# Tile plan of a mixture of experts moved into the stage before it, with earlier weight loads and an earlier send

**Trace summary.** One profiled execution on the slowest core, in us unless ns is written; L12 is line 12 of the kernel. 1 busy time (PEld: TensorE's weight loads), 2 busy tenths in 40 slices (PEclk: granted clock), 3 DMA queues, 4 the chain that ended last, 5 costly groups with the idle time before them and its releaser, 6 DMA issues. The chain is left out here.

```text
span 1810.3 us, 43116 instructions
## 1 busy us (share of the span) xinstructions
PE 1551.2 (86%) x13362; PEld 1241.6 (69%) x13363; DVE 919.8 (51%) x2820; ACT 765.7 (42%) x1490; POOL 720.9 (40%) x1082
## 2 busy tenths in 40 slices
PE   8678998999466569999999789899999940999999
PEld 5468987998355447777777655565555520899998
DVE  3780133023268825554555647777777752333333
ACT  7575300610064333332333056576667630444443
POOL 0351400310054467766667222555555662111111
PEclk9558999999775589999999989999999975999999
DMA  6331398169786521111111000111111114333333
GB/s 168 106 101 46 100 239 233 68 178 246 220 246 182 151 74 52 51 46 44 46 48 36 1 13 25 36 42 41 40 40 40 40 45 159 94 103 101 104 102 94
DMA packets 178100, 171.98 MB, mean 95 GB/s; under 512 B 34359, under 2 KB 164137, under 8 KB 176454
## 3 DMA queue, kind: packets, MB, share of 16 engines
q1 hardware_dynamic: 162422, 136.96, 26.8%
q0 software_dynamic: 15552, 33.33, 6.0%
HBM read 117.27 MB, written 52.93 MB: 94 GB/s over the span
## 5 line engine op out<-in xcount | busy, mean ns | idle before, releaser
L895 POOL DMA_INDIRECT xs_f<-xn_dram,rows x240 | 228.3, 951 | 113.7 <-issue 67.8
L1830 ACT ACTIVATE hid_i<-p_ui,b1e 128x256 f32<-128x256 f32 x280 | 117.3, 470 | 205.1 <-PE p_ui L1783 203.3
L1515 DVE TENSOR_TENSOR probs_g<-p_sc,decay 126x1008 f32<-126x1008 f32 x128 | 153.6, 1200 | 63.2 <-PE p_sc L1287 62.1
L476 PE MATMUL p_c<-x_buf,toep 126*126 126x128 f32 x768 | 158.7, 289 | 21.6 <-DMA toep<-filt_dram 17.4
L529 DVE TENSOR_TENSOR x_buf<-p_c,x_buf 126x512 f32<-126x512 f32 x64 | 44.2, 691 | 210.5 <-PE p_c L477 210.5
L477 PE MATMUL p_c<-x_buf,toep 126*126 126x128 f32 x768 | 149.0, 276 | 0.0
L1471 POOL DMA_INDIRECT xs_dram<-xs,idx x128 | 128.9, 1007 | 49.2 <-issue 46.6
L492 ACT ACTIVATE x_buf<-p_p 126x512 f32<-126x512 f32 x128 | 79.0, 617 | 150.0 <-PE p_p L455 150.0
L1020 ACT ACTIVATE hid<-p,b 128x512 f32<-128x512 f32 x128 | 88.0, 687 | 126.7 <-PE p L951 125.7
L1794 PE MATMUL p_yi<-w,hid_i 128*128 x1120 | 138.3, 277 | 0.4 <-issue 0.2
L476 PEld LDWEIGHTS p_c<-x_buf,toep 126*126 126x126 f32 x768 | 116.3, 191 | 31.8 <-issue 13.5
(11 more groups left out here) (233 smaller groups left out, 3059.9 us busy)
## 6 DMA issues: line engine op xcount, KB each, us to landing
toep<-filt_dram SPq DMA_DIRECT2D x192, 248.1 KB
xs_i<-xs_dram SPq DMA_DIRECT2D x70, 128.0 KB, 2.0
h_i<-h_dram SPq DMA_DIRECT2D x70, 128.0 KB, 2.0
out<-res SPq DMA_DIRECT2D x70, 128.0 KB, 1.7
h_dram<-ht SPq DMA_DIRECT2D x32, 252.0 KB
att_dram<-x_buf POOLq DMA_DIRECT2D x4, 2016.0 KB, 10.8
h<-h_dram SPq DMA_DIRECT2D x16, 504.0 KB
att<-att_dram SPq DMA_DIRECT2D x64, 126.0 KB
```

The source lines that it names most:

```text
L476: pe.matmul(to, near, x[:, o, :, p, ch * B:(ch + 1) * B], start=True, stop=False)
L895: pool.indirect_dma_start(xs[:, c % 2, b, :], None, xn_dram[:, :], bass.IndirectOffsetOnAxis(ap=rows[:, p, b * EP + c:b * EP + c + 1], axi ...
L1515: dve.tensor_tensor(probs[:, n % 2, :, :].rearrange("t (r p) x -> t r (p x)", p=2), p_s[0:HALF, :, 0:2 * HALF], decay[:, :, :].rearrange(" ...
L1830: m = act.activation(hid[:, u, c, :], p_u[u][c // 2][:, c % 2 * RB:(c % 2 + 1) * RB], ACT.Relu, bias=b1e[:, u, c:c + 1])
```

**Old kernel.**

| what | value |
|---|---|
| median of 3 runs | 1816.23 us (1810.03 to 1820.14) |
| the profiled execution, its own time | 1812.06 us |
| its span in the profile | 1810.3 us |
| TensorE busy | 1551.2 us (86%) |
| VectorE busy | 919.8 us (51%) |
| ScalarE busy | 765.7 us (42%) |
| GpSimd busy | 720.9 us (40%) |

**Task.**

```python
q = (x @ wq.T + bq); k = (x @ wk.T + bk); v = (x @ wv.T + bv)      # 8 heads of 16
scores = einsum('bihd,bjhd->bhij', q, k) / sqrt(D) * decay          # causal
h = h + silu(x @ wg.T + bg) * einsum('bhij,bjhd->bihd', scores, v)
xf = layernorm(h).reshape(-1, 128)
probs = softmax(xf @ Wg + bg)
pmax, routes = max(probs), argmax(probs)
xs = xf * pmax[:, None]
for e in range(8):
    y = relu(xs @ W1[e] + b1[e]) @ W2[e] + b2[e]                     # 128 -> 512 -> 128
    out_tok = where((routes == e)[:, None], y, out_tok)
h = h + out_tok[argsort(routes)]
```

**Change tried.** The planning moves to the end of the retention's block. It holds tile number t on partition t (70 partitions x 8 experts), so that a tile's number is a scalar of its partition; three transposes on TensorE and one copy bring the three columns back to one partition. The weights, the constants and two of the zero blocks are loaded or written at the start of the retention's queue; the zero rows behind the regions follow the last places. The send of a group has a lag of six turns in place of seven and stands behind `rows` in the list. `plan_tiles` is gone.

```diff
 @block.sync
 def _(sp):
+    sp.dma_start(kk[:, :], d["kk"]).then_inc(plan_in, 16)
+    sp.dma_start(number[:, :], bass.AP(d["number"].tensor, 0, [[0, NK], [1, E]])).then_inc(plan_in, 16)
+    w1, b1, w2, b2 = weights1
+    for name, to in (("w1_1", w1), ("b1_1", b1), ("w2_1", w2)):
+        sp.dma_start(to, d[name]).then_inc(weights_in, 16)
+    sp.dma_start(b2, bass.AP(d["b2_1"].tensor, 0, [[0, 128], [1, E * F]])).then_inc(weights_in, 16)
+    sp.wait_ge(zero_set, 1)
+    sp.dma_start(zero_rows(h3_dram[TOK:TOK + RB, :]), zeros[:, :]).then_inc(zero_out, 16)
+    sp.dma_start(zero_rows(xs_dram[DUMMY_IN:DUMMY_IN + RB, :]), zeros[:, :]).then_inc(zero_out, 16)
...
     staggered(sp, RX, ((0, store),))
+    sp.wait_ge(ends_ready, 1)
+    for e in range(E):
+        row = sp.value_load(vi[0:1, 0, e:e + 1], min_val=e * REG, max_val=e * REG + TOK)
+        sp.dma_start(zero_rows(xs_dram[bass.ds(row, RB), :]), zeros[:, :]).then_inc(zero_out, 16)
     for u in range(2):
         sp.wait_ge(h3_out[u], 16 * (NQ // 2))
+    sp.wait_ge(zero_out, 16 * (E + 2))
+    sp.wait_ge(weights_in, 64)
...
+    pe.wait_ge(plan_ready, 1)
+    for r in range(3):
+        m = pe.transpose(p_r[0:1, r * NK:(r + 1) * NK], tf[:, r:r + 1], ident[0:NK, 0:NK])
+    m.then_inc(plan_t, 1)
...
 @block.gpsimd
 def _(pool):
+    pool.memset(zeros[:, :], 0.0).then_inc(zero_set, 1)
...
-    staggered(pool, RX, ((1, decay_q), (3, rstd), (7, send), (5, rows)), HEAD)
+    staggered(pool, RX, ((1, decay_q), (3, rstd), (5, rows), (6, send)), HEAD)
...
     dve.wait_ge(idx_done, NQ // 2)
-    dve.tensor_copy(base[:, :], cum[:, :, Q2])
+    dve.tensor_copy(vi[0:1, 0, :], cum[0:1, :, Q2]).then_inc(ends_ready, 1)
+    dve.wait_ge(plan_in, 32)
+    count, tiles, off, first, last, unit = (v[:, r, :] for r in range(6))
+    region, at = base[0:NK, :], kk[:, 0:1]
+    ch = Chain(dve, plan_step)
+    ch.link(dve.tensor_tensor(count, cum[0:NK, :, Q2], region, ALU.subtract))
...
+    dve.tensor_scalar(a[:, :], last, at, None, ALU.is_gt)
+    ch.link(dve.tensor_scalar(ind[:, :], first, at, None, ALU.is_le))
+    dve.tensor_scalar(first, first, at, -float(RB), ALU.subtract, ALU.mult)
+    ch.link(dve.tensor_tensor(ind[:, :], ind[:, :], a[:, :], ALU.mult))
...
+    ch.link(dve.tensor_reduce(tf[:, :], val[:, :, :], AX.X, ALU.add))
...
+    m.then_inc(plan_ready, 1)
+    dve.wait_ge(plan_t, 1)
+    dve.tensor_copy(tab[:, :, :], p_r[0:1, 0:3 * NK].rearrange("o (r t) -> o r t", r=3))
...
-    ch.link(dve.tensor_tensor(a[:, :, :], kk[:, :, :], wide(last), ALU.is_lt))
-    ch.link(dve.tensor_tensor(ind[:, :, :], kk[:, :, :], wide(first), ALU.is_ge))
...
-    ch.link(dve.tensor_copy(tab[:, :, :], tf[:, :, :]))
...
-        retain_and_route(nc, k, ident, small, h, norm_h, kept, base, xs_dram, h3_dram)
...
-        plan_tiles(nc, k, d, base, tab, xs_dram, h3_dram, weights1)
+        retain_and_route(nc, k, d, ident, small, h, norm_h, kept, base, xs_dram, h3_dram, weights1, tab)
```

More of the change, by code:

```diff
@@ L1103, in _, with retain_and_route @@
             add(STEPS - 1)
-def retain_and_route(nc, k, ident, small, h, norm_h, kept, base, xs_dram, h3_dram):
+def retain_and_route(nc, k, d, ident, small, h, norm_h, kept, base, xs_dram, h3_dram, weights1, tab):
     ctx = ExitStack()
@@ L1165, in retain_and_route @@
         idx = k.sb(ctx, "idx", [HALF, RX, QT], I32)
+        zeros = k.sb(ctx, "zeros", [128, RB // 128 * F])
+        kk = k.sb(ctx, "kk", [NK, 1])
+        number = k.sb(ctx, "number", [NK, E])
+        v = k.sb(ctx, "v_h", [NK, 6, E])
+        vi = k.sb(ctx, "vi_h", [NK, 3, E], I32)
+        a = k.sb(ctx, "a_h", [NK, E])
+        ind = k.sb(ctx, "ind", [NK, E])
+        val = k.sb(ctx, "val", [NK, 3, E])
+        tf = k.sb(ctx, "tf", [NK, 3])
         p_s = ctx.enter_context(nc.psum_tensor("p_sc", [128, PAIRS, 512], FP32))
@@ L1215, in retain_and_route @@
         sent = [k.sem(f"sent{w}") for w in range(RX)]
+        zero_set = k.sem("zero_set")
+        zero_out = k.sem("zero_out")
+        plan_in = k.sem("plan_in")
+        weights_in = k.sem("weights_in")
+        ends_ready = k.sem("ends_ready")
+        plan_step = k.sem("plan_step")
+        plan_ready = k.sem("plan_ready")
+        plan_t = k.sem("plan_t")
         block = ctx.enter_context(nc.Block())
@@ L1219, in tokens, with zero_rows @@
             return slice((2 * b + half) * HALF, (2 * b + half + 1) * HALF)
+        def zero_rows(ap):
+            return ap.rearrange("(p r) f -> p (r f)", p=128)
         @block.sync
         def _(sp):
+            sp.dma_start(kk[:, :], d["kk"]).then_inc(plan_in, 16)
[7 more added lines that the diff above has]
+            sp.dma_start(zero_rows(xs_dram[DUMMY_IN:DUMMY_IN + RB, :]), zeros[:, :]).then_inc(zero_out, 16)
             def store(q, w, i):
@@ L1650, in _ @@
+            dve.tensor_copy(vi[0:1, 0, :], cum[0:1, :, Q2]).then_inc(ends_ready, 1)
[3 more added lines that the diff above has]
+            ch = Chain(dve, plan_step)
+            dve.memset(unit, 1.0)
+            ch.link(dve.tensor_tensor(count, cum[0:NK, :, Q2], region, ALU.subtract))
             ch.link(dve.tensor_scalar(tiles, count, float(RB - 1), None, ALU.add))
@@ L1652, in _ @@
             ch.link(dve.tensor_scalar(vi[:, 2, :], vi[:, 1, :], RB.bit_length() - 1, None, ALU.logical_shift_right))
+            dve.tensor_tensor_scan(off, unit, count, 0.0, ALU.mult, ALU.add)
             ch.link(dve.tensor_copy(tiles, vi[:, 2, :]))
-            ch.link(dve.tensor_tensor_scan(off, ones, count, 0.0, ALU.mult, ALU.add))
-            ch.link(dve.tensor_tensor(off, off, count, ALU.subtract))
-            ch.link(dve.tensor_tensor_scan(last, ones, tiles, 0.0, ALU.mult, ALU.add))
+            dve.tensor_tensor(off, off, count, ALU.subtract)
@@ L1658, in _ @@
+            ch.link(dve.tensor_tensor_scan(last, unit, tiles, 0.0, ALU.mult, ALU.add))
             ch.link(dve.tensor_tensor(first, last, tiles, ALU.subtract))
-            def wide(r):
-                return r.unsqueeze(1).to_broadcast([1, NK, E])
-            ch.link(dve.tensor_tensor(a[:, :, :], kk[:, :, :], wide(last), ALU.is_lt))
-            ch.link(dve.tensor_tensor(ind[:, :, :], kk[:, :, :], wide(first), ALU.is_ge))
-            ch.link(dve.tensor_tensor(ind[:, :, :], ind[:, :, :], a[:, :, :], ALU.mult))
@@ L1666, in _ @@
[L1666 to L1674, removed]
@@ L1675, in _ @@
-            ch.link(dve.tensor_tensor(a[:, :, :], ind[:, :, :], wide(number), ALU.mult))
-            ch.link(dve.tensor_reduce(tf[:, 2, :], a[:, :, :], AX.X, ALU.add))
-            ch.link(dve.tensor_copy(tab[:, :, :], tf[:, :, :]))
+            dve.tensor_scalar(a[:, :], last, at, None, ALU.is_gt)
+            ch.link(dve.tensor_scalar(ind[:, :], first, at, None, ALU.is_le))
+            dve.tensor_scalar(first, first, at, -float(RB), ALU.subtract, ALU.mult)
+            ch.link(dve.tensor_tensor(ind[:, :], ind[:, :], a[:, :], ALU.mult))
@@ new lines, in _ @@
+            for r, start in enumerate((region, off)):
+                m = dve.tensor_tensor(val[:, r, :], first, start, ALU.add)
+            ch.link(m)
+            for r, none in enumerate((DUMMY_IN, DUMMY_OUT)):
+                m = dve.tensor_scalar(val[:, r, :], val[:, r, :], -float(none), None, ALU.add)
+            ch.link(m)
+            for r in range(2):
+                dve.tensor_tensor(val[:, r, :], val[:, r, :], ind[:, :], ALU.mult)
+            ch.link(dve.tensor_tensor(val[:, 2, :], number[:, :], ind[:, :], ALU.mult))
@@ L1680, in mixture1 @@
+            ch.link(dve.tensor_reduce(tf[:, :], val[:, :, :], AX.X, ALU.add))
+            for r, none in enumerate((DUMMY_IN, DUMMY_OUT)):
+                m = dve.tensor_scalar(tf[:, r:r + 1], tf[:, r:r + 1], float(none), None, ALU.add)
+            m.then_inc(plan_ready, 1)
+            dve.wait_ge(plan_t, 1)
+            dve.tensor_copy(tab[:, :, :], p_r[0:1, 0:3 * NK].rearrange("o (r t) -> o r t", r=3))
 def mixture1(nc, k, ident, tab, xs_dram, h3_dram, out, weights1):
@@ L1944, in constants @@
             "first_row": np.repeat(L * np.arange(B, dtype=np.float32), EP)[None, :],
-            "kk": np.repeat(np.arange(NK, dtype=np.float32), E).reshape(1, NK, E)}
+            "kk": np.arange(NK, dtype=np.float32).reshape(NK, 1)}
     return {**more, "ident": np.eye(128, dtype=np.float32), "pe_t": np.ascontiguousarray(pe.T)}
```

**Predicted.** A string of waits between retention and second mixture, not a compute engine, sets the time there; GpSimd's sends remain as bound. Mixture start moves from 1532.1 to about 1507.0, 25 us: 1816 - 25 = 1791 us, between 1781 and 1799.

**Outcome.** Run time went down by 1.6%.

| what | before | after |
|---|---|---|
| median | 1817.15 us (1810.03 to 1820.14, 4 runs) | 1787.16 us (1785.49 to 1787.93, 4 runs) |
| ratio, 95% interval | | 0.9844 (0.982 to 0.9867) |
| profiled execution, span | 1812.06, 1810.3 us | 1787.49, 1785.8 us |

The change made the kernel 30 us faster; the forecast was 1791 us, between 1781 and 1799. The two profiled executions lie 24.5 us apart and not 30, since the one after reached the retention 5.6 us later, through stages that both kernels share. From there on the gain has three parts: the hole between the retention and the mixture, the mixture, and the retention.

A forecast was written before the change was run, and what follows sets the result against it.

The forecast's parts named there:

- the block with its boundary: Between retention and mixture: planning, zero rows, weights and boundary leave the path; planning ready before 1495, under the sends; 20 us.
- one group of sends: Retention's tail: lag six leaves one quartet of sends less behind the last indices, 5.0 us.
- The sends as the floor: Retention's tail: GpSimd's unbroken sends set the end; last issued at 1501.1, landed at 1503.5, mixture starts at about 1507.0.
- the retention's turns: Retention's steady turns: no gain was forecast.
- TensorE's clock: Start of the mixture: no gain from the clock was forecast.
- The strongest way to a slower kernel: Retention: sends wait for the turn's own indices, each of 32 turns grows about 1 us; 1823 us; slower, chance 0.02.
- The weights' traffic: Retention's start: loads moved there, counted with the longer turns in giving back 32 us in the slower case.

**Why the prediction was right, and where it missed.**

- **Main cause.** 25 of the 30 us lie in the hole between the retention and the mixture: from the last index cast to the mixture's first load passed 46.6 us before and 21.4 us after. VectorE's planning, the zero rows and the weight loads no longer stand between the last send and the mixture. The forecast was just that: 20 us for the block with its boundary, 5 us for one group of sends (four indirect DMAs) less behind the last indices. With the planning and the zero rows put back in a block of their own behind the retention, everything else as changed, the kernel took 1798.33 us in place of 1787.16, and the hole was 32.5 us. With only the lag and the order of the sends changed in the kernel before, it took 1807.3 us, and the hole was 41.7 us.
- **The sends as the floor.** The prediction said that GpSimd's sends, issued without a break to the end of the retention, set the end of the hole: that the last would be issued 1501.1 - 1486.3 = 14.8 us after the last index cast, and the mixture start 5.9 us after that. It was 1503.31 - 1488.55 = 14.8 us, and the mixture's first read of the table came at 1509.3, 6.0 us after that. The old, longer plan, put under the sends as well, cost nothing that the time shows: 1786.7 us.
- **The lag in the hole.** 5.0 us were forecast for the four sends that the new lag takes out of the hole; the new kernel with the old lag and order had a hole 5.1 us longer, the old kernel with the new ones a hole 4.9 us shorter.
- **The step that missed.** The prediction gave nothing for the retention's turns and for TensorE's clock, and so fell 4 us short of the gain: the retention took 3.3 us less and the mixture 1.7 us less. The new lag and order are worth another 5 us in the retention: with the old ones, GpSimd's scaling of rows (2.04 us) once ran together with VectorE's cast of the indices, the cast was held from 0.17 to 2.65 us, TensorE stood 3.23 us and went on at a granted clock of 0.50, and the pair of turns took 31.1 us in place of 26.2. With the old lag and order alone put back in the new kernel, that cast took 2.66 us at the same turn again, and the kernel 1797.88 us; with the new ones alone in the old kernel no index cast took over 0.54 us, the retention was 5.0 us shorter, and the kernel took 1807.3 us. The Trainium skill, SBUF — State Buffer, section "SBUF: two separate sides", says that VectorE operations of some kinds (in a two-port performance mode, or with two inputs in SBUF) and GpSimd share one port pair as an exclusive lock: whichever starts first holds it for the whole instruction, and the other blocks. The trace agrees on the end: cast and scaling ended within 0.03 us of each other. It does not show the scaling to be first: the cast's record begins 0.58 us before the scaling's, while GpSimd was issuing a send, and the cast was held over both instructions of the scaling. That this lock is the cause is the page's word and the fit of the ends; the runs show only that the slow cast comes and goes with lag and order.
- **The mixture's start.** TensorE's granted clock was 0.50 (1.2 GHz) throughout the first 12.9 us of the mixture before; after, it averaged 0.69, that is, it came back sooner to 2.4 GHz, and the mixture took 1.7 us less. Before, TensorE had stood still throughout the 45.7 us ahead of the mixture; after, it did three transposes in the 20.5 us ahead of it. The transposes are not the reason: with the old plan under the sends TensorE did nothing in the 21.8 us ahead of the mixture, and the clock averaged 0.69 all the same. With the new lag and order alone in the old kernel, where TensorE stood still for 40.7 us, it was 0.50. That points to the shorter standstill, but no run changed its length alone.
- **The fear that did not come true.** The strongest way to a slower kernel was that each turn grows because the send waits for the turn's own indices. It does wait, 45.0 us in all over 15 times, but GpSimd has that time: in the loop, pairs of turns take 26.0 us in both kernels. The weights' traffic at the retention's start cost nothing that can be seen either: with the loads moved to the tail the retention took 432.8 us, and 432.7 us in the kernel that loads them early and differs from the changed one only in the plan's layout. The retention of the changed kernel itself took 434.4 us; its first turn was 11.33 us long and not 10.12, and the granted clock was low there a second time, 0.52 from 1059.9 to 1063.3. Why it fell just there stays open.

**What to carry to other kernels.**

A stretch in which one engine alone finishes is room for everything else that the next stage needs: first ask what the floor of that stretch is (here GpSimd's sends), then move work under it, and only then make the work shorter. Here overlapping the old, slow plan was worth as much as overlapping a fast one, and making it fast without overlap left 11 us on the table. When an engine's list is reordered, look at which instruction of another engine now runs beside each: a tiny operation on the path of waits can take fifteen times its time beside a long one of the neighbour (2.65 us in place of 0.17 here).

**What the runs showed of the hardware that was not expected.**

- Short VectorE instructions that met GpSimd's row scaling were held and ended within 0.1 us of it: the index cast (2.65 in place of 0.17 us), a comparison on 70x8 elements after the change (2.72 in place of 0.23 us), and an `is_equal` in the tail of the kernel before (L1559, 1.00 in place of 0.17 us). The new order does not end all such meetings: the last index cast but one of the changed kernel, begun at 1479.82, took 0.54 us and ended 0.03 us behind a scaling (1478.15 + 2.18 = 1480.33). A longer one, a comparison on 1x560 elements in the old layout, took 3.18 in place of 0.73 us and ended 0.6 us behind the scaling. The other direction shows too: beside 1x560 operations of VectorE, GpSimd's indirect DMAs took up to 1.41 us in place of 0.98.
- The stages ahead of the retention, the same code in all seven kernels, differ by up to 10 us between profiled executions: the first `q_decay` of the retention came between 1048.57 and 1058.48. Part of it is there by the end of the convolutions (their last filter product began between 476.1 and 483.6). So an effect of 5 us is better read from the stage in the trace than from four times.
